# Attention in a Flamingo block: the turning of q and that of k each wait for their own high and low parts

## What was changed

TensorE no longer waits for all four high parts and both low parts of a pair before step 0. Ahead of step 0 (q) it waits for the first two high parts and the first low part, ahead of step 2 (k) for all of them. VectorE's low part of q waits for the first two high parts, that of k for all four. The order of every engine's instructions is as before.

```diff
                 def turn(n, j):
                     e, which, half = j // 4, j // 2 % 2, j % 2
+                    if j in (0, 2):
+                        eng.wait_ge(high.sem, high.at(n, j + 2))
+                        eng.wait_ge(low.sem, low.at(n, j // 2 + 1))
                     if j == 0:
-                        eng.wait_ge(high.sem, high.at(n, 4))
-                        eng.wait_ge(low.sem, low.at(n, 2))
                         past(eng, (row_dve, row_act)[half], n - 1, 1)
...
                 def take_low(n, o):
-                    eng.wait_ge(high.sem, high.at(n, 4))
+                    eng.wait_ge(high.sem, high.at(n, 2 * o + 2))
```

## What the kernel has to compute

```python
q = rope(q, pos)
k = rope(k, pos)
scores = jnp.einsum('bqhd,bkhd->bhqk', q, k) / np.sqrt(HD).astype(np.float32)
mask = jnp.tril(jnp.ones((l, l), dtype=bool))
scores = jnp.where(mask, scores, jnp.float32(-1e+30))
p = jax.nn.softmax(scores, axis=-1)
o = jnp.einsum('bhqk,bkhd->bqhd', p, v)
```

## Baseline

| | |
|---|---|
| time, median of 3 runs | 2368.22 us (2366.9 to 2369.29) |
| the profiled execution's own time | 2370.22 us |
| span of the profile | 2368.3 us |
| PE busy, whole span | 2051.8 us (87%) |
| DVE, ACT, POOL busy, whole span | 1409.7, 981.7, 409.8 us |
| stretch 700 to 800 us, in the attention: PE, DVE, ACT, POOL busy | 92.68, 71.46, 75.34, 59.89 us |
| granted clock of TensorE in that stretch | 0.98 |

### One profiled run, no edit

How to read it: one execution, slowest core, us unless ns; L and a number is a source line. 1 busy time by engine, 2 the same in 40 slices (tenths; PEclk the granted TensorE clock), 3 DMA queues, 4 the chain that set the end, 5 groups by cost and what they waited for, 6 DMA issues and landing times.

```text
span 2368.3 us, 25199 instructions
## 1 busy us (share of the span) xinstructions
PE 2051.8 (87%) x9650; PEld 1401.6 (59%) x9650; DVE 1409.7 (60%) x1546; ACT 981.7 (41%) x1371; POOL 409.8 (17%) x322
## 2 busy tenths in 40 slices
PE   0688986899999995457998999999999999999998
PEld 0144554555555552235876767766777667766786
DVE  2456865767677672585854763955747747657300
ACT  2466652477777775315326333025243034340200
POOL 0000001655555550000000000110001110011111
PEclk9799997799999997779999999999999999999999
DMA  9376453666656664242646655865856865668666
GB/s 212 71 156 140 104 122 122 213 226 220 214 207 216 223 213 166 89 164 80 253 179 237 240 205 184 239 194 229 294 201 173 267 211 207 244 209 253 156 178 140
DMA packets 180169, 452.91 MB, mean 191 GB/s; under 512 B 64086, under 2 KB 64342, under 8 KB 164942
## 3 DMA queue, kind: packets, MB, share of 16 engines
q1 hardware_dynamic: 145566, 311.67, 39.4%
q0 software_dynamic: 32752, 129.41, 19.2%
q10 hardware_dynamic: 1728, 10.18, 1.2%
HBM read 304.04 MB, written 147.16 MB: 191 GB/s over the span
## 4 chain that ended last, share of the span: by engine, by line
PE 48%; DVE 5%; DMA 4%; ACT 2%; issue 1%; POOL 0%; POOLq 0%; SPq 0%; DVEq 0%; ACTq 0%
PE ps L1608 17%; PE ps L1421 8%; PE ps L1422 8%; PE ps L1423 8%; PE ps L1440 3%; DMA sign_h<-sign_h_scratch 2%; PE ps L1479 1%; PE ps L1488 1%; DMA up<-up_s_scratch 1%; DVE Y L1911 1%; PE ps L1529 1%; ACT L1637 1%; PE ps L1517 1%; DMA wall_a<-wall_s_scratch 1%; ACT E_mlp L1660 0%
## 5 line engine op out<-in xcount | busy, mean ns | idle before, releaser
L1608 PE MATMUL ps<-XH,sign_h 128*128 128x512 f32 x768 | 313.0, 408 | 9.0 <-DMA sign_h<-sign_h_scratch 8.9
L1608 PE MATMUL ps<-XL,sign_h 128*128 128x512 f32 x768 | 300.2, 391 | 0.0
L995 DVE TENSOR_REDUCE maxes<-ps 128x1 f32<-128x512 f32 (+3 forms) x384 | 208.3, 555 | 116.7 <-PE ps L835 85.4
L1421 PE MATMUL ps<-ZH,up 128*128 128x512 f32 x512 | 219.2, 428 | 11.3 <-DVE ZL L1936 8.9
L1422 PE MATMUL ps<-ZL,up 128*128 128x512 f32 x512 | 202.3, 395 | 0.0
L1423 PE MATMUL ps<-ZH,up 128*128 128x512 f32 x512 | 202.1, 395 | 0.0
L928 ACT ACTIVATE probs<-ps 128x512 f32<-128x512 f32 (+3 forms) x384 | 167.5, 485 | 41.0 <-PE ps L860 26.9
L1608 PEld LDWEIGHTS ps<-XH,sign_h 128*128 128x128 f32 x768 | 144.8, 189 | 56.7 <-issue 14.6
L876 PE MATMUL ps<-probs,v_ones 128*64 128x512 f32 (+3 forms) x768 | 173.1, 530 | 0.0
L832 PE MATMUL ps<-turned_k,turned_q 96*128 96x512 f32 (+3 forms) x384 | 159.4, 428 | 12.0 <-DVE maxes L995 10.3
L1608 PEld LDWEIGHTS ps<-XL,sign_h 128*128 128x128 f32 x768 | 144.9, 189 | 34.9 <-issue 6.2
(11 more groups left out here) (296 smaller groups left out, 4238.5 us busy)
## 6 DMA issues: line engine op xcount, KB each, us to landing
sign_h<-sign_h_scratch SPq DMA_DIRECT2D x256, 256.0 KB, 3.7
up<-up_s_scratch SPq DMA_DIRECT2D x58, 1024.0 KB, 6.2
proj<-proj_s_scratch SPq DMA_DIRECT2D x58, 632.0 KB, 3.9
X<-in_x POOLq DMA_DIRECT2D x16, 1024.0 KB, 17.8
xn_scratch<-X SPq DMA_DIRECT2D x16, 1024.0 KB, 14.2
sign_raw<-in_sign SPq DMA_DIRECT2D x32, 512.0 KB, 7.7
sign_h_scratch<-sign_high SPq DMA_DIRECT2D x32, 512.0 KB, 3.5
sign_l_scratch<-sign_low SPq DMA_DIRECT2D x32, 512.0 KB, 4.9
```

The source lines that it names most:

```text
L995: eng.tensor_reduce(MAXES[:, e, q, k0 // T:k0 // T + 1], ps[:, MX[m % 2], 0:w], AX.X, ALU.max).then_inc(mx_read.sem, mx_read.unit)
L1421: eng.matmul(out_ap, lh, rh, start=start, stop=False, skip_group_check=True)
L1608: mm = eng.matmul(ps[:, sign_bank(m)], s[q][:, f], x[:, n], start=n + w == 0, stop=n == NF - 1 and w == len(operands) - 1, skip_group_chec ...
```

## Expected

TensorE was taken to set the attention stage's pace, VectorE's copy to limit the gain. 15.4 to 18.6 us over 14 pairs, about 0.5 and 0.68 us gave 16.6 to 19.8, taken as 17: 2351.2 us, range 2346.5 to 2358.5.

## On the chip

Run time went down by 1.2%.

The kernel after the change takes 2338.0 us (median of 6 runs, 2334.15 to 2343.72), the kernel before, run beside it, 2367.56 us (2365.49 to 2369.99). The ratio is 0.9877, 95% interval 0.9858 to 0.9895: 1.2% faster, about 29.5 us.

A forecast was written before the change was run, and what follows sets the result against it.

The forecast's parts named there:

- What held the turning back: Attention stage, TensorE: k's low part holds up the turning of q, which does not read it; 25.7 us in 15 waits.
- VectorE's wait: Start of the attention stage: VectorE's own wait binds nothing, as q's low part starts when its row copies end.
- a way to lose: TensorE, freed at the turning, would need to lose clock for a slower time; slower was given 0.03.
- the wait itself: TensorE's wait ahead of the turning of q: 1.1 to 1.33 us for each of 14 pairs, 15.4 to 18.6 us.
- VectorE copies the turned q only behind k's low part: Limit on the gain in each pair: VectorE's copy moves only from 710.36 to 709.8 us, by 0.55 us.
- TensorE's wait for VectorE's maxima: Rival: this wait swallows the gain, only 0.3 us a pair survives, 2363.5 us; the same time was given 0.1.
- the two terms: First pairs: about 0.5 us for the pair of the 7.1 us wait, and 0.68 us at the stage's start.

## Review

### Why the prediction was right in its direction and too small

- **What held the turning back: right.** TensorE waited for k's low part (what is left of k when its rounded high part is taken off) before it turned q (transposed it), which does not read it. With TensorE's waits changed alone the kernel took 2343.84 us and, in a second measurement, 2339.6 us, against 2366.82 and 2368.89 us of the kernel before beside it; the whole change took 2338.0 and 2340.69 us. With VectorE's wait changed alone it took 2367.33 us, no gain, and the forecast gave that part none.
- **Main cause of the outcome.** A round of the attention lasts from one pair's turning of q to that of the next. Thirteen steady rounds went from 397.1 to 368.8 us, 28.3 us of the 29.5 us. Of these, 13 times 1.49 us = 19.4 us is the wait, and 6 times 1.48 us = 8.9 us is TensorE's clock.
- **The step that failed: the clock was left out of the sum.** The forecast took TensorE's idle time as lost time and nothing more, and mentioned the clock only as a way to lose. In the kernel before, six of the thirteen rounds took 31.3 us instead of 29.85: in them TensorE, 1.3 to 1.9 us after it had started again behind its idle time ahead of the turning, fell to the lower of its two clock levels for some time, so that the weighted sum of v took 1.98 us instead of 1.08. From 500 to 820 us the granted clock was 0.97, after the change 1.00. That idle time is the cause is shown by a kernel that kept every wait and only filled the idle time with ten unused matmuls: its rounds stayed at 29.94 us, the slow ones went, and it took 2356.78 us, 10 us less than before. Around 741 us the granted clock is 0.54 and then 0.89 in two stretches of 3 us, so 1.7 us of full clock are lost; the slow rounds were 1.48 us longer. The Trainium skill (TensorE: Matmul & The Clock Gate, "HAM oscillation — how this bites in real kernels") puts the price of such a stretch at its length times (1 - 1.2/2.4), and describes loops whose waits, for DMA and longer than those here, let the clock fall again and again. The trace nearly agrees with that price, with 1.48 us for 1.7.
- **A second term was too small: the wait itself, taken at 1.1 to 1.33 us a round.** It was worth 1.49 us. The forecast cut it because VectorE copies the turned q only behind k's low part. That copy did come late, 1.34 us after the start of the turning instead of 0.48, but nothing on TensorE's path waited for it: TensorE's wait for VectorE's maxima grew only from 10.3 to 11.0 us over the stage. The gain is above the 1.35 us of idle time shown, since the turning now starts 0.16 us before the modelled end of the matmul ahead of it (686.63 against 686.79 us). Of the 12.5 us between the 17 us forecast and the 29.5 us measured, the clock is 8.9 us and most of the rest is this term.
- **The first pairs: a number that came near by luck.** 1.2 us were forecast for the stage's start and the second pair; from the first load to the turning of the third pair the time fell by 0.9 us, from 64.6 to 63.7 us. That does not bear out the two terms. In the eight profiles of the two kernels and the experiments this time runs from 60.6 us, at a granted clock of 0.67, to 68.9 us, at 0.53, so TensorE's clock moves it by more than what was forecast.
- **The rest scatters.** The stage ahead of the change ended 4.4 us earlier in the profile after, and 4.1 us were given back behind the rounds. In eight profiles of kernels that share that first stage its end lies between 395.9 and 400.4 us. Of the 4.1 us, 2.7 lie between the last pair's turning and the next stage's first matmul, where the granted clock was 0.85 before and 0.81 after.

Still open: why some idle times of 1.35 us bring the lower clock and others don't. With the wait in every second pair only, the thirteen rounds had one such stretch instead of six. Open too is why, with TensorE's waits changed alone, the lower clock lasted longer at the start of the stage in both profiles (68.8 and 68.9 us to the turning of the third pair, against 63.7 and 63.3 us with the whole change). The kernel's time does not show this difference: the runs of one kernel scatter by 4 to 16 us.

### What to carry to other kernels

Let a wait name the data that its instruction reads: one wait for everything, ahead of a batch, holds the first step back to the last input. When TensorE sets the pace, look at the granted clock round by round before a price is put on its idle times; where rounds with the same work differ in length, the clock is a term of the sum of its own. Whether the clock is that term can be measured by filling the idle time with matmuls that nobody uses.

### What the runs showed of the hardware that was not expected

- Idle times of 1.35 us, once in a round of 30 us and with TensorE busy for 93% of the time, were followed by the lower clock in six of thirteen rounds; with the idle time ahead of the turning cut to about 0.2 us by unused matmuls, the granted clock was 1.00 in all stretches read of these rounds. Each fall came 1.3 to 1.9 us after TensorE had started again.
- Ten added matmuls of 256 columns in each of 15 pairs made the kernel 10 us faster. The ten take 1.35 us, but they ran in time that TensorE would have idled away, and the low clock did not follow.
